# A one-layer language-model tower: the order of its head, and the preparation of its last MLP's rows

### What is the reference?

```python
def step(acc, shard):
    start, W = shard
    idx = jnp.clip(x - start, 0, vs - 1)
    return (acc + W[idx], None)
out, _ = jax.lax.scan(step, acc0, (starts, kernel))
h = out + shards * bias + pos_emb
h = h + attn(layernorm(h), w_qkv, w_dense)      # 32 heads, 8 groups, causal
h = h + ffn(layernorm(h), up, down, perm)       # 16 heads of 64 -> 256 -> 64, gelu, channels permuted
```

### What does the change do?

The head's list of steps is put in another order. The positions and the first weights are loaded only when the edge rows have landed. The additions of the positions (`J`) move from GpSimd to VectorE. The sums `B` of the first sequence leave the two `fb` banks for six banks that attention does not use yet (`first_bank`), with semaphores of their own. The first weight tiles are split at other steps. ScalarE runs one-column dummy activations that load the tables of Sqrt (head, and last sequence's statistics) and Gelu. In the end, `end P` of pair p + 1 stands ahead of the products of pair p, and the first subtraction waits for the mean alone.

```diff
-START = ("A G0 G1 G2 G3 J0 J1 J2 J3 B0 B1 La0 B2 Lb0 B3 La1 B4 Lb1 X0 X1 B5 La2 B6 Lb2 X2 X3 B7 La3 Lb3 X4 X5 X6 X7 "
+START = ("A G0 G1 G2 G3 J0 B0 B1 J1 La0 B2 B3 Lb0 J2 La1 X0 X1 Lb1 B4 B5 J3 La2 X2 X3 Lb2 B6 B7 La3 X4 X5 Lb3 X6 X7 "
          "Q0 K Q1 V VT")
...
+    steps += end("P", 0)
     for p in range(PAIRS):
-        steps += end("P", p) + end("U", 4 * p) + end("U", 4 * p + 1)
+        if p + 1 < PAIRS:
+            steps += end("P", p + 1)
+        steps += end("U", 4 * p) + end("U", 4 * p + 1)
         if p > 0:
             steps += end("O", p - 1)
         steps += end("U", 4 * p + 2) + end("U", 4 * p + 3)
...
-            first = Step("X", 0, 0, min(m // 2 * 2 + 1, 7)) if m < 8 else Step("Q", 0, 0, 0)
+            first = Step("B", 0, 0, m) if m < 4 else Step("X", 0, 0, m - 3) if m < 10 else Step("Q", 0, 0, 0)
...
+        def first_bank(i):
+            return (sc[:, 0, :], sc[:, 1, :], sc[:, 2, :], tp[:, 0, :], tp[:, 1, :], pv[:, :])[i % 6]
...
+            sp.wait_ge(edge_in, 144)
             positions(first_pos)
             for m in range(RAW):
                 load(m)
...
+                    if s.b == 0 and s.i > 5:
+                        pe.wait_ge(first_free, s.i - 5)
+                    dst = start_job(s) if s.b > 0 else first_bank(s.i)
...
+            act.wait_ge(zeroed, 4)
+            act.activation(warm[:, 0:1], ones[:, 0:1], ACT.Sqrt)
...
+                elif s.kind == "Z" and s.i == 0 and s.b == B - 1:
+                    act.activation(warm[:, 1:2], ones[:, 0:1], ACT.Sqrt)
...
+                    if s.b == B - 1:
+                        act.activation(warm[:, 2:3], ones[:, 0:1], ACT.Gelu)
...
-                    act.activation(h_tok[:, c, half * S:(half + 1) * S], fb[:, bank(s), :], copy)\
-                       .then_inc(bank_free[bank(s)], 1)
+                    act.activation(h_tok[:, c, half * S:(half + 1) * S], first_bank(s.i), copy)\
+                       .then_inc(first_free, 1)
...
+                elif s.kind == "J":
+                    dve.wait_ge(pos_in[s.i], 16)
+                    dve.wait_ge(gathered[s.i], 16)
+                    dve.tensor_tensor(h_tok[:, s.i, :], h_tok[:, s.i, :], first_pos[:, s.i, :], ALU.add)\
+                       .then_inc(h_placed, 1)
...
                 elif s.kind == "end P":
                     if s.i == 0:
-                        dve.wait_ge(*free(Step("Y", s.b, 0, 1)))
                         dve.wait_ge(*free(Step("Y", s.b, 0, 0)))
                     at = end_y[:, s.i, :]
                     dve.wait_ge(end_turned[s.i], 16)
                     dve.tensor_tensor(at, end_rows[:, s.i, :], mean2[:, :], ALU.subtract).then_inc(end_centred, 1)
+                    if s.i == 0:
+                        dve.wait_ge(*free(Step("Y", s.b, 0, 1)))
...
-                elif s.kind == "J":
-                    pool.wait_ge(pos_in[s.i], 16)
-                    pool.wait_ge(gathered[s.i], 16)
-                    pool.tensor_tensor(h_tok[:, s.i, :], h_tok[:, s.i, :], first_pos[:, s.i, :], ALU.add)\
-                        .then_inc(h_placed, 1)
```

More of the change, by code:

```diff
@@ L143, in __init__ @@
     def __init__(self):
-        jobs = [s for s in STEPS if s.kind in JOBS]
+        jobs = [s for s in STEPS if s.kind in JOBS and s[:2] != ("B", 0)]
         self.at = {s: n for n, s in enumerate(STEPS)}
@@ L280, in tower_kernel @@
         inv_sum = sb("inv_sum", [P, TT], F32)
+        warm = sb("warm", [P, 3], F32)
         with ExitStack() as own:
@@ L312, in tower_kernel @@
         h_placed = sem("h_placed")
+        first_full = sem("first_full")
+        first_free = sem("first_free")
         h_stats = sem("h_stats")
@@ L562, in _ @@
                     half, c = s.i // 4, s.i % 4
-                    if s.i == 0:
+                    if s.i == 0 and s.b > 0:
                         pe.wait_ge(*free(Step("B", s.b, 0, 7)))
+                    elif s.i == 0:
+                        pe.wait_ge(first_free, 8)
                     four(start_job(s), lambda j: h_tok[:, c, (4 * half + j) * P:(4 * half + j + 1) * P])
@@ L581, in _ @@
                         pe.wait_ge(coef_rest, 1)
-                    dst = start_job(s)
+                    if s.b == 0 and s.i > 5:
+                        pe.wait_ge(first_free, s.i - 5)
+                    dst = start_job(s) if s.b > 0 else first_bank(s.i)
                     mm = pe.matmul(dst, coef[:, s.b * S + c * P:s.b * S + (c + 1) * P],
@@ L587, in _ @@
                         mm = pe.matmul(dst, ident[:, :], h_tok[:, c, half * S:(half + 1) * S], start=False, stop=True)
-                    mm.then_inc(job_full, 1)
+                    mm.then_inc(job_full if s.b > 0 else first_full, 1)
                 elif s.kind == "X":
@@ L710, in _ @@
                     if s.b == 0:
-                        act.wait_ge(*free(Step("B", 0, 0, 2 * s.i)))
-                        act.wait_ge(*free(Step("B", 0, 0, 2 * s.i + 1)))
+                        act.wait_ge(first_free, 2 * s.i + 2)
                     normalise_tokens(s.b, s.i % TT)
@@ L860, in _ @@
                         dve.wait_ge(gathered[c], 16 * s.b + 16)
-                    dve.wait_ge(job_full, full(s))
+                    if s.b > 0:
+                        dve.wait_ge(job_full, full(s))
+                    else:
+                        dve.wait_ge(first_full, s.i + 1)
                     if s.b > 0:
@@ L864, in _ @@
                         dve.wait_ge(*free(s))
-                    dve.bn_stats(stats[:, c, half, :], at if s.b > 0 else fb[:, bank(s), :]).then_inc(h_stats, 1)
+                    dve.bn_stats(stats[:, c, half, :], at if s.b > 0 else first_bank(s.i)).then_inc(h_stats, 1)
                     if half == 1:
```

### What did one profiled run look like?

The page is one execution under the profiler, slowest core; times in us unless marked ns, Lnnn a source line. Parts: engine busy times, 40 slices in busy tenths (PEclk is TensorE's granted clock), DMA queues, the critical chain, the costliest instruction groups (busy, mean ns, idle before and its releaser), DMA issues.

```text
span 2689.3 us, 35616 instructions
## 1 busy us (share of the span) xinstructions
PE 2603.3 (97%) x12864; PEld 2104.8 (78%) x12864; DVE 1247.8 (46%) x3110; ACT 1233.7 (46%) x3052; POOL 916.6 (34%) x730
## 2 busy tenths in 40 slices
PE   4999999999999999999999999999999999999996
PEld 2788888887877777888887877788888778778872
DVE  4444444454544444455454444446545344434443
ACT  3544444445454454445445454544544444454432
POOL 4333333332333333433233333343332233333312
PEclk8999999999999999999999999999999999999998
DMA  4222223322322222432222222252232222222222
GB/s 126 79 67 75 75 71 109 88 75 59 102 79 82 80 75 87 125 83 63 75 87 80 86 87 78 75 137 66 69 97 72 71 87 87 91 63 75 67 75 71
DMA packets 112129, 221.49 MB, mean 82 GB/s; under 512 B 13394, under 2 KB 13394, under 8 KB 111956
## 3 DMA queue, kind: packets, MB, share of 16 engines
q1 hardware_dynamic: 104400, 193.78, 24.3%
q0 software_dynamic: 7424, 25.17, 3.4%
q10 hardware_dynamic: 132, 0.27, 0.0%
HBM read 202.40 MB, written 16.78 MB: 81 GB/s over the span
## 4 chain that ended last, share of the span: by engine, by line
PE 91%; DVE 4%; ACT 3%; issue 1%; DMA 0%; ACTq 0%; POOL 0%; DVEq 0%
PE fb L435 22%; PE fb L437 21%; PE fb L436 21%; PE tp L456 4%; PE sc L435 2%; PE sc L436 2%; PE sc L437 2%; PE sc L499 2%; PE fb L508 2%; PE pv L435 2%; PE pv L437 2%; PE pv L436 2%; PE sc L447 1%; ACT w_hi L633 1%; PE fb L493 1%; PE pv L468 1%
## 5 line engine op out<-in xcount | busy, mean ns | idle before, releaser
L927 POOL TENSOR_TENSOR w_lo<-w_raw,w_hi 128x512 fp32r<-128x512 f32 x640 | 818.9, 1295 | 1595.2 <-ACT w_hi L633 1595.2
L435 PE MATMUL fb<-xn_hi,w_hi 128*128 128x512 f32 x1536 | 610.8, 398 | 3.4 <-DVE stats L835 1.7
L437 PE MATMUL fb<-xn_hi,w_lo 128*128 128x512 f32 x1536 | 601.6, 392 | 0.0
L436 PE MATMUL fb<-xn_lo,w_hi 128*128 128x512 f32 x1536 | 600.4, 391 | 0.0
L633 ACT ACTIVATE w_hi<-w_raw 128x512 fp32r<-128x512 f32 x640 | 382.6, 632 | 386.7 <-PE fb L437 383.4
L435 PE MATMUL fb<-at_hi,w_hi 128*128 128x512 f32 x992 | 394.8, 398 | 8.2 <-DVE hacc L830 6.1
L649 ACT ACTIVATE prob<-sc,neg_max 128x128 f32<-128x128 f32 (+3 forms) x512 | 262.9, 526 | 280.0 <-DVE neg_max L783 279.1
L437 PE MATMUL fb<-at_hi,w_lo 128*128 128x512 f32 x992 | 387.9, 391 | 0.0
L436 PE MATMUL fb<-at_lo,w_hi 128*128 128x512 f32 x992 | 387.2, 390 | 0.0
L435 PEld LDWEIGHTS fb<-xn_hi,w_hi 128*128 128x128 f32 x1536 | 289.4, 188 | 81.8 <-issue 18.8
L437 PEld LDWEIGHTS fb<-xn_hi,w_lo 128*128 128x128 f32 x1536 | 289.2, 188 | 61.9
(11 more groups left out here) (142 smaller groups left out, 3457.6 us busy)
## 6 DMA issues: line engine op xcount, KB each, us to landing
w_raw<-in_w_qkv SPq DMA_DIRECT2D x384, 256.0 KB, 2.7
w_raw<-in_w_dense SPq DMA_DIRECT2D x256, 256.0 KB, 2.6
h_rows<-hacc SPq DMA_DIRECT2D x32, 256.0 KB, 2.4
h_tok<-in_pos SPq DMA_DIRECT2D x12, 512.0 KB, 6.0
mlp_w<-in_w_mlp SPq DMA_DIRECT2D x24, 256.0 KB, 3.0
first_pos<-in_pos SPq DMA_DIRECT2D x4, 512.0 KB, 10.2
end_w<-in_w_mlp SPq DMA_DIRECT2D x8, 256.0 KB, 4.0
hacc<-in_x_row SPq DMA_DIRECT2D x3, 192.0 KB, 13.9
```

Of the source, the lines that this page charges most:

```text
L435: pe.matmul(dst, a_hi, b_hi, start=first, stop=False)
L436: pe.matmul(dst, a_hi, b_lo, start=False, stop=False)
L437: return pe.matmul(dst, a_lo, b_hi, start=False, stop=last)
L927: pool.tensor_tensor(w_lo[:, m % RW, :], w_raw[:, m % RAW, :], w_hi[:, m % RW, :], ALU.subtract)\
```

### What were the times without the change?

| what | value |
|---|---|
| time, median of 3 runs | 2688.04 us (2687.57 to 2689.64) |
| the profiled execution: its time, its span | 2691.08 us, 2689.3 us |
| TensorE busy | 2603.3 us, 97% of the span |
| VectorE, ScalarE, GpSimd busy | 46%, 46%, 34% |
| granted TensorE clock over the span | 0.994 |
| 0 to 50 us: TensorE busy in each stretch of 10 us | 0.00, 0.00, 5.25, 6.81, 6.05 us |
| 60 to 70 us: TensorE busy | 10.00 us |
| 2660 to 2690 us: TensorE busy | 15.31 us |
| 50 to 60 us: granted TensorE clock | 0.53 |
| 10 to 20 us: DMA busy share, rate | all of it, 393 GB/s |

### What was expected?

It took TensorE to be busy almost without a break behind 54.84 us, and the last MLP to be bound by a loop through VectorE. Head 9 plus tail 7 gave 16 us off 2688: 2672 us, range 2665 to 2680.

### Did it help?

Change in run time: -0.43%.

| | before | after |
|---|---|---|
| time, median | 2689.15 us (5 runs) | 2677.14 us (5 runs, 2676.41 to 2678.52) |
| ratio to before | | 0.9957, 95% interval 0.9943 to 0.9972 |
| span of the profiled execution | 2689.3 us | 2676.7 us |
| first projection starts | 54.84 us | 51.58 us |
| first scores to last head's first scores | 80.9 to 2585.5 us, 2504.6 | 77.3 to 2582.2 us, 2504.9 |

The kernel is 12.0 us faster. The middle takes the same time in both traces, so all of it lies in the two ends: of the 12.6 us between the two spans, 3.3 stand ahead of the first projection and 9.2 behind the last dense sum.

A forecast was written before the change was run, and what follows sets the result against it.

The forecast's parts named there:

- 7 from the tail: Last MLP: six idle gaps removed give 6.4 us and the earlier first subtraction 0.7; the loop falls to about 4.1 to 4.2.
- idle time of 1.06 us per pair: Last MLP's loop: TensorE waits 1.06 us of each 5.11 us pair for the next rows; preparing one pair ahead removes it.
- The table loads in the tail: Tail: the two table loads wait for data anyway, so loading them early was counted as nothing.
- the earlier subtraction: Tail: the first subtraction, now behind the mean alone, adds 0.7 us to the gain.
- VectorE and GpSimd disturbing each other in the head: Head: moving GpSimd's additions should bring edge casts from 2.71 to 0.69 us and the subtraction from 3.24 to 1.22.
- The edge rows landing near 8 us: Head: with rows landing near 8, the edges are ready near 13.5 instead of 24.6, 11 us earlier.
- The first projection near 46 us, 9 us earlier: Head's end: followed chunk by chunk through one order of VectorE and ScalarE, the first projection starts near 46 instead of 54.84.
- the table load: Head: a table load of 1.28 us leaves the chain.
- the separate banks: Head: sums no longer wait for each other's copies, worth about 1 us.
- its way to a slower kernel: Head: positions and weights arrive late, so ScalarE's first weight copies delay its later work some 20 us; 2696 us, slower 0.03.
- the projection's own first matmuls would stay slow: Head's end: TensorE's slow clock at the first projection's start should stay as it was.
- Four additions on VectorE, about 4 us in the chain: Head: VectorE pays four additions of about 1.25 us each; the first and part of the rest lie in the chain.

### Why the time fell by 12 us, and not by 16

**The cause of the outcome is the last MLP's loop.** With that loop's edits alone in the kernel before (each pair's rows prepared one pair ahead, the first subtraction behind the mean alone) the kernel took 2680.01 us against 2689.35, so 9.3 of the 12 us by the medians, and the stretch behind the last dense sum took 53.6 us against 63.0. Before, VectorE prepared the next pair's rows only behind the sum of the pair before, and TensorE stood still for them. A pair took 5.11 us and now takes 3.79, and TensorE has no gap left in the loop.

The forecast had the shares the other way round, 9 us from the head and 7 from the tail. The head brought 3.3 and the tail 9.2. The two errors go against each other: it is in part luck that 2677.14 us lies inside the forecast's 2665 to 2680.

**The tail: the mechanism was right, its size was taken at 7 us and came out at 9.** The rows gave an idle time of 1.06 us per pair, but 1.32 us was won, and a pair takes 3.79 us, not 4.1 to 4.2. A row of TensorE runs to the modelled end of its last matmul. Where matmuls follow without a gap, the next start hides that end: four products upward take 1.92 us in one go, and 1.06 and 1.13 (the latter a row's own length) when broken in two, which is 0.27 more and with the 1.06 us of idle time gives what was won. A loop's period is the safer measure. Six turns give 8.0 us so, where 6.4 were forecast. The stretch from the last dense sum to the first product downward is 1.1 us shorter (15.12 instead of 16.25), where 0.7 was forecast. About 0.7 of it is the earlier subtraction. The product for the mean took 0.96 less (1.12 us in this execution and 2.08 in the one before, where the granted clock was already 0.50 from 2632 us on; with the loop's edits alone it took 1.34, so that part varies), and the first products upward took 0.6 longer. The table loads in the tail counted for nothing, as forecast: the tail took 53.6 us without the early ones and 53.8 with them, and without them gelu's table was in place 1.65 us before gelu had data.

**VectorE and GpSimd disturbing each other in the head: right.** The forecast read the edge rows' slow casts (2.71 us) and subtraction (3.24 us) as the price of GpSimd's additions of the positions beside them. With the additions on VectorE they took 0.68 and 1.22 us, also with the loads left to run as before and the DMA engines full (403 GB/s), so the DMA's traffic was not the cause. GpSimd paid too: an addition took 2.97 us on average beside VectorE's work and 2.34 alone. Even an operation on one column shows it in the trace after: the shift at 34.54 us took 1.23 us instead of 0.14 and ended at 35.77, when GpSimd's own subtraction (34.50 + 1.26) ended. The Trainium skill, "SBUF — State Buffer", section "Who interferes with whom", has VectorE contend with GpSimd for a shared port pair when VectorE's operation has two inputs in SBUF and GpSimd's reads SBUF, or when VectorE casts in a two-port mode; there whoever issues first holds the pair for the whole instruction. The shift, which has two inputs in SBUF and ended with GpSimd's subtraction, agrees.

**The edge rows landing near 8 us: wrong, and without measurable weight.** They landed at 10.2 us, with gathers still in the queues (6.3 us from issue to landing, the last issued by 8.7 us), and the edges were ready at 15.63 instead of 13.5. By then the held-back positions came last, at 16.1. With the hold taken out the kernel took 2677.02 us, 0.1 less; the edges were ready at 16.72, 1.1 us later, but the first addition started at 16.76 instead of 16.30: more than half of what the hold wins for the edges it takes from the positions.

**The step that failed: the first projection near 46 us, 9 us earlier.** It started at 51.58 instead of 54.84, 3.3 us earlier. The forecast's sum counted the edges, the additions, the table load and the separate banks. It put at nothing the wait for the positions, ScalarE's copies of the weights (they stood only in its way to a slower kernel) and any change of TensorE's products. The edges were ready 9.0 us earlier, not 11: 2.0 us less. The first addition then waited 0.7 us for its positions. Between the edges and the projection the chain of waits (the pieces of work that each released the next) lost a table load of 1.1 us and gained 3.7 us of additions, about as forecast. It also gained 2.3 us of ScalarE's copies of the first weight tiles, none of which stood in it before, and TensorE's pieces took 15.4 us in sum instead of 14.3. Edges, positions, weight copies and TensorE together are 6.1 us, and the forecast was 5.7 us off. What the separate banks brought can't be told apart. This account is read from the two chains; no run moved the weight copies alone, so their share isn't shown by experiment.

**TensorE's slow rate: worth 6.4 us in the head after, and not new in it.** Of the products with the identity in the chain after, five took 1.7 to 2.1 us and a sixth 1.26, with waits for VectorE between the pairs; before, four took 1.71 or 1.72 and two 0.87. With useless matmuls put into TensorE's waits the same products took 0.87 to 1.13 us, the first projection started at 45.13, and the kernel took 2670.27 us. That this is near the forecast's 46 doesn't bear the forecast out: it took its 9 us off a head in which four of these six products were slow, and the change did not make them faster. Whether the useless matmuls would win as much in the head before was not run. The two rates are a factor of two apart (1.72 and 0.87 us; 0.43 and 0.23 us for a matmul of 512 columns in a row of them), which answers to the two levels of 1.2 and 2.4 GHz. The Trainium skill, "TensorE: Matmul & The Clock Gate", section "What's actually happening", puts them down to a gate that follows how busy the array has been; the run with the useless matmuls agrees, since the same products fell from 1.72 to 0.87 us when only more work stood around them. That the projection's own first matmuls would stay slow, as forecast, is what happened (0.43 us each).

**Four additions on VectorE, about 4 us in the chain: sized rightly, and not what set the head's end.** Each took 1.18 to 1.29 us after, and three of them stood in the chain. With all four left there and TensorE fast, the head ended 6.4 us earlier. With the additions put back on GpSimd alone, the kernel took 2680.46 us, 3.3 more than after, since an addition takes 2.34 us there and GpSimd's queue holds them behind weight tiles that wait for the first chunk's statistics (the second addition started at 25.95 instead of 22.69 us).

What stays open: the head's own share. By the medians it is 2.9 us (2680.01 less 2677.14), and the slowest run after (2678.52) is just below the fastest with the loop's edits alone (2678.84), but the two ratios' intervals overlap. Two executions of the same old head started the first projection at 54.84 and at 53.38 us, depending on when TensorE became fast: in the second only two of five such products in the chain were slow (1.71 and 1.47 us), and it took 28.0 us from the ready edges on instead of 30.2.

### What carries over to other kernels?

In a start-up stage with waits between its matmuls, TensorE may run at its slow rate, and how many of its products do so can differ between two executions of the same code; price them by the slow row unless a trace shows the fast one in a stage with such waits. Keeping TensorE busy was worth 6.4 us here. In a loop that passes through two engines, look for preparation that sits behind the previous turn's result only by the order of the list, and measure the gain by the loop's period, not by the idle time printed in a row. Before moving work off an engine, look at what its queue holds back: on GpSimd the order of steps tied the additions to the weights, and on VectorE it did not.

### What did the runs show of the hardware that was not expected?

The granted-clock column did not show the head's slow stretch. The windows view of after (busy us of PE, PEld, DVE, ACT, POOL, each with its count; then clock, DMA share, GB/s), and of the run with TensorE kept busy:

```profile
17.00:36.00 19.00, 13.54 (x24) 6.00 (x25) 9.42 (x18) 7.79 (x15) 6.54 (x5) 1.00 0.55 172
```

```profile
17.00:36.00 19.00, 16.24 (x52) 7.71 (x53) 13.91 (x27) 11.87 (x22) 8.87 (x7) 1.00 0.57 182
```

Both print 1.00, though a product took 1.72 us in the first and 0.87 in the second. Early in a trace, the duration of a known matmul is the witness of the rate, not that column.
